# Mixture of experts on one core: token rows turned four tiles ahead, the last expert's weights split inside the expert stage

## The edit

The expert stage gets three homes each for gathered rows, split rows and result rows; rows are gathered, split and turned four tiles ahead instead of three, and a tile's turns are issued ahead of the store. The last expert's weights are no longer loaded and split ahead of the stage, but inside it, in six pieces of 128 x 512, one every third tile; the four pieces of the first late group's tokens follow, and then the twelve row tiles that are added to the early groups' results, which GpSimd now adds from SBUF instead of by accumulating DMAs. A piece is split two tiles behind its load. `slot_map` moves from the third early group into the second group's `down`, and the tables of scales are worked out there. Loops over late groups are unrolled on every engine.

```diff
-HIGH_DOWN = [[], [dn(2), gu(3), dn(3)], [gu(7), dn(7)]]
+HIGH_DOWN = [[], [dn(2), gu(3), dn(3)], []]
-LOW_DOWN = [[], [dn(1), gu(2), dn(2), gu(3)], [gu(7), dn(7)]]
+LOW_DOWN = [[], [dn(1), gu(2), dn(2), gu(3)], []]
+LAST_E = NE - 1
+PIECES = KH + KM
+        X_AHEAD = U
+        R = 3
+        LAST_AT, LOAD_STEP, SPLIT_LAG, ADD_LAG = 1, 3, 2, 8
+        X_AT = LAST_AT + LOAD_STEP * PIECES
+        ROWS_AT = X_AT + LOAD_STEP * KH
-        xrow = xb[:, 0:1024].bitcast(F16).rearrange("p (b s h) -> p b s h", b=2, s=2)
+        xrow3 = sb("xrow3", [P, H])
+        xrow = [home.bitcast(F16).rearrange("p (s h) -> p s h", s=2)
+                for home in (xb[:, 0:512], xb[:, 512:1024], xrow3[:, :])]
-        xg = area1[:, 0:1024].rearrange("p (b h) -> p b h", b=2)
+        xg = [area1[:, 0:512], area1[:, 512:1024], area2[:, 1536:2048]]
-        ysb = area2[:, :].rearrange("p (b h) -> p b h", b=U)
+        ysb = area2[:, 0:R * H].rearrange("p (b h) -> p b h", b=R)
-        ..., ps_map = ..., bank[4]
+        ..., ps_map = ..., bank[1]
 # SyncE
-            for n in range(gu(2), CHUNKS):
+            for n in range(gu(2), gu(LAST_E)):
                 load_chunk(n)
+            def load_last(n):
+                if n:
+                    sp.wait_ge(last_lo_ok, n)
+                ...   # one piece of w_gate and w_up, or of w_down, into x_piece
+            def load_row(t):
+                if t:
+                    sp.wait_ge(x_added, t)
+                ...
+                sp.dma_start(x_piece, x[t * P:(t + 1) * P, :]).then_inc(xr_in, 16)
             def turn(j, last=False):
                 for b in range(LAST if last else U):
                     i = j * U + b
-                    if not (static and i < AHEAD):
-                        store_y(i - AHEAD, (b - AHEAD) % U)
-                    if not last:
-                        turn_x(i + AHEAD, (b + AHEAD) % U, static and i + AHEAD < U)
-                    turn_h(i, b)
-                    if static and U <= i < U + 2 * KH and i % 2 == 0:
-                        load_piece((i - U) // 2)
+                    if i + X_AHEAD < TILES:
+                        turn_x(i + X_AHEAD, b, False)
+                    turn_h(i, b)
+                    if not (static and i < AHEAD):
+                        store_y(i - AHEAD)
+                    if i in range(LAST_AT, X_AT, LOAD_STEP):
+                        load_last((i - LAST_AT) // LOAD_STEP)
+                    if i in range(X_AT, ROWS_AT, LOAD_STEP):
+                        load_piece((i - X_AT) // LOAD_STEP)
+                    if i in range(ROWS_AT, ROWS_AT + LOAD_STEP * EARLY * TPG, LOAD_STEP):
+                        load_row((i - ROWS_AT) // LOAD_STEP)
 # GpSimd
-                pool.wait_ge(p_ok, t + 1)
-                nc.gpsimd.dma_start(acc[:, t, :], x[t * P:(t + 1) * P, :], accum_op=ALU.add).then_inc(x_added, 16)
+                pool.wait_ge(xr_in, 16 * (t + 1))
+                nc.gpsimd.tensor_tensor(acc[:, t, :], acc[:, t, :], x_piece, ALU.add).then_inc(x_added, 1)
 # ScalarE (VectorE alike for the low parts)
-                    if not last:
-                        x_high_e(i + AHEAD, ...)
+                    if i + X_AHEAD < TILES:
+                        x_high_e(i + X_AHEAD)
...
+                    loaded = i - SPLIT_LAG
+                    if loaded in range(LAST_AT, X_AT, LOAD_STEP):
+                        n = (loaded - LAST_AT) // LOAD_STEP
+                        act.wait_ge(last_in, 16 * (n + 1 + min(n + 1, KH)))
+                        A(last_part(n, 0), x_piece, C, scale=last_scale(n)).then_inc(last_hi_ok, 1)
...
+            x_high_e(2)
+            x_high_e(3)
             act.wait_ge(tiles_ok, 1)
-            x_high_e(2, 2, 32, 16)
 # VectorE, early groups
-                    if s == 2 * KS + 1:
-                        token_slots()
-                        chunk_scales(FIRST_SUM, CHUNKS, 4)
...
                 for n in LOW_DOWN[g]:
                     chunk_low(n)
-            tile_hots()
-            tile_scales(1)
-            tile_scales(0)
+                    if n == dn(1):
+                        token_slots()
+                        chunk_scales(FIRST_SUM, CHUNKS, 4)
+                if g == 1:
+                    tile_hots()
+                    tile_scales(1)
+                    tile_scales(0)
 # TensorE
             def down(g):
                 for m in range(KS):
-                    if m == 0 and early(g) and g == 2:
-                        pe.wait_ge(map_ok, 1)
+                    if m == KS - 1 and early(g) and g == 1:
+                        slot_map()
...
-                pe.wait_ge(p_ok, 2 * TPG)      # in slot_map
+                pe.wait_ge(h_ok, 2 * KS)
...
+                    if s == 2 * KS + 1:
+                        pe.wait_ge(map_ok, 1)
                     gate_up(s, m, g, first=s < 2)
-                    if s == 2 * KS:
-                        slot_map()
...
+                if i == T // P:                # in expert_gate_up
+                    pe.wait_ge(last_lo_ok, PIECES)
-            pe.wait_ge(lo_ok, CHUNKS)
+            pe.wait_ge(lo_ok, gu(LAST_E))
-            with pe.Fori(EARLY + 1, NG) as g:
+            for g in range(EARLY + 1, NG):
```

More of the change, by code:

```diff
@@ L248, in moe_kernel @@
         ch_in, ms_in = sems("ch_in", CHUNKS), sems("ms_in", CHUNKS)
-        x_added = sem("x_added")
+        xr_in, x_added = sem("xr_in"), sem("x_added")
         cast = sem("cast")
@@ L263, in moe_kernel @@
         p_mm, p_ok = sem("p_mm"), sem("p_ok")
-        eidx_ok, xg_in, xp_in = sem("eidx_ok"), sems("xg_in", 2), sem("xp_in")
+        eidx_ok, xg_in, xp_in = sem("eidx_ok"), sems("xg_in", R), sem("xp_in")
+        last_in, last_hi_ok, last_lo_ok = sem("last_in"), sem("last_hi_ok"), sem("last_lo_ok")
         x_go, h_go = sem("x_go"), sem("h_go")
@@ L271, in moe_kernel @@
         ehhi_ok, ehlo_ok, ey_mm, ey_ok, y_out = (sem("ehhi_ok"), sem("ehlo_ok"), sem("ey_mm"),
-                                                 sem("ey_ok"), sems("y_out", U))
+                                                 sem("ey_ok"), sems("y_out", R))
         tiles_ok = sem("tiles_ok")
@@ L304, in chunk_parts, with last_part, last_scale @@
             return st, gu_part(e, 0), gu_part(e, 1)
+        def last_part(n, part):
+            if n < KH:
+                return gu_part(LAST_E, part)[:, n * 2 * M:(n + 1) * 2 * M]
+            return dn_part(LAST_E, part)[:, (n - KH) * H:(n - KH + 1) * H]
+        def last_scale(n):
+            c = gu(LAST_E) if n < KH else dn(LAST_E)
+            return scale[:, c:c + 1]
         @block.sync
@@ L368, in _, with store_y @@
             load_x(2)
-            for n in range(gu(2), CHUNKS):
+            for n in range(gu(2), gu(LAST_E)):
                 load_chunk(n)
-            def store_y(i, b):
+            def store_y(i):
                 sp.wait_ge(ey_ok, i + 1)
-                sp.dma_start(slot_rows[bass.ds(i * P, P), :], ysb[:, b, :]).then_inc(y_out[b], 16)
+                sp.dma_start(slot_rows[i * P:(i + 1) * P, :], ysb[:, i % R, :]).then_inc(y_out[i % R], 16)
             def turn_x(i, b, first):
@@ L380, in turn_x @@
                 sp.sem_inc(x_go, 1)
[L381 removed]
+                sp.dma_start_transpose(xts[b], xrow[i % R].rearrange("p s h -> p (s h)")).then_inc(xts_in[b], 16)
             def turn_h(i, b):
@@ L386, in turn_h @@
                 sp.dma_start_transpose(hts[:, b, :, :], hrow[:, b % 2, :, :].rearrange("p s m -> p (s m)")).then_inc(hts_in[b], 16)
+            def load_last(n):
+                if n:
+                    sp.wait_ge(last_lo_ok, n)
+                if n < KH:
+                    sp.dma_start(x_piece[:, 0:M], w_gate[LAST_E, n * P:(n + 1) * P, :]).then_inc(last_in, 16)
+                    sp.dma_start(x_piece[:, M:2 * M], w_up[LAST_E, n * P:(n + 1) * P, :]).then_inc(last_in, 16)
+                else:
+                    sp.dma_start(x_piece, w_down[LAST_E, (n - KH) * P:(n - KH + 1) * P, :]).then_inc(last_in, 16)
+            def load_row(t):
+                if t:
+                    sp.wait_ge(x_added, t)
+                else:
+                    sp.wait_ge(xlo_ok, EARLY * KH + KH)
+                    sp.wait_ge(p_ok, EARLY * TPG)
+                sp.dma_start(x_piece, x[t * P:(t + 1) * P, :]).then_inc(xr_in, 16)
             def load_piece(k):
@@ L390, in load_piece @@
                     sp.wait_ge(xlo_ok, EARLY * KH + k)
+                else:
+                    sp.wait_ge(last_lo_ok, PIECES)
                 sp.dma_start(x_piece, xT_v[:, k, EARLY * GT:(EARLY + 1) * GT]).then_inc(xp_in, 16)
@@ L407, in _ @@
             turn_x(2, 2, True)
+            turn_x(3, 3, True)
             for j in range(TURNS - 1):
@@ L411, in _ @@
             for i in range(TILES - AHEAD, TILES):
-                store_y(i, i % U)
+                store_y(i)
             def late(g, first=False, last=False, first_old=None, q0=None):
@@ L425, in late @@
                     sp.wait_ge(xlo_ok, g * KH + KH)
```

(112 more changed lines are left out.)

11 lines of the change are left out of this document (4 added, 7 removed).

## The computation

```python
# x: 8 x 512 x 512 fp32 = 4096 tokens of H = 512; E = 8 experts of M = 256, K = 2 chosen per token
logits = (x @ wt.T + repeat(g @ wg.T)) / 2
topk_w, topk_idx = top_k(softmax(logits), 2)
topk_w = topk_w / (topk_w.sum(-1) + 1e-20)
y_all = (leaky(x @ w_gate[e]) * (x @ w_up[e])) @ w_down[e]        # each expert e
y = (y_all[topk_idx] * topk_w).sum(over the two)
p = leaky(x @ sw_gate) * (x @ sw_up) @ sw_down                    # shared experts, width 512
out = x + y + p
```

## The kernel as it stood

| what | value |
|---|---|
| median of 3 runs | 636.19 us (634.27 to 636.88) |
| profiled execution, its own time | 636.72 us |
| its span in the profile | 634.9 us |
| busy: PE, DVE, ACT, POOL | 586.1, 407.9, 322.3, 182.1 us |
| granted TensorE clock, mean | 0.978 |
| DMA moved | 143.68 MB, mean 226 GB/s |

### Its profile

One profiled execution on the slowest core, in us unless ns is written; L12 is line 12 of the kernel. 1 busy time (PEld: TensorE's weight loads), 2 busy tenths in 40 slices (PEclk: granted clock), 3 DMA queues, 4 the chain that ended last, 5 costly groups with the idle time before them and its releaser, 6 DMA issues.

```text
span 634.9 us, 9965 instructions
## 1 busy us (share of the span) xinstructions
PE 586.1 (92%) x2594; PEld 288.1 (45%) x2594; DVE 407.9 (64%) x895; ACT 322.3 (51%) x603; POOL 182.1 (29%) x259
## 2 busy tenths in 40 slices
PE   6999997599789779999999998999999999999997
PEld 1234635366334324444444443444444646464745
DVE  2688679638765465666666665666534868687745
ACT  3638985516455466666666665666542222222220
POOL 0000011203622122223322232222006756565500
PEclk9999999869789999999999999999999999999999
DMA  8959788864789779998999999999938696969541
GB/s 296 401 199 371 239 297 239 267 164 165 140 206 211 191 200 209 248 228 220 250 213 251 231 227 201 230 205 226 213 97 295 203 325 192 316 192 313 161 153 66
DMA packets 175563, 143.68 MB, mean 226 GB/s; under 512 B 119776, under 2 KB 136160, under 8 KB 175520
## 3 DMA queue, kind: packets, MB, share of 16 engines
q1 hardware_dynamic: 162992, 104.60, 61.9%
q0 software_dynamic: 12528, 38.54, 23.3%
HBM read 88.19 MB, written 27.00 MB: 181 GB/s over the span
## 4 chain that ended last, share of the span: by engine, by line
PE 41%; DMA 21%; DVE 18%; ACT 9%; issue 5%; SPq 5%; DVEq 0%; POOL 0%; ACTq 0%; POOLq 0%
PE bank L1171 18%; PE bank L1109 8%; PE bank L1185 7%; DMA xb<-xb 5%; DMA htx<-xb 5%; PE bank L1126 4%; DVE wexp L757 3%; DMA htx<-in_xT 2%; PE bank L1088 2%; DMA wexp<-in_xT 2%; ACT wexp L552 2%; DMA area<-in_x 2%; DVE gs_t L924 2%; DVE gs_t L922 2%; DMA out_dram<-area 1%
## 5 line engine op out<-in xcount | busy, mean ns | idle before, releaser
L1171 PE MATMUL bank<-wexp,xb 128*128 x432 | 101.5, 386 | 13.8 <-DMA xb<-xb 9.5
L1171 PE MATMUL bank<-wexp,htx 128*128 x420 | 98.0, 384 | 11.2 <-DMA htx<-xb 11.2
L1109 PE MATMUL bank<-htx,swgu 128*128 128x512 f16 x480 | 104.6, 379 | 0.0
L1185 PE MATMUL bank<-wexp,area 128*128 x426 | 103.2, 379 | 0.0
L468 POOL DMA_INDIRECT area<-in_x,idx_e x71 | 73.7, 1038 | 37.3 <-issue 31.6
L1171 PEld LDWEIGHTS bank<-wexp,xb 128*128 128x128 f16 x432 | 41.9, 99 | 69.4 <-issue 22.9
L508 POOL DMA_INDIRECT wexp<-slot_rows,idx_c x64 | 68.2, 1066 | 16.1 <-issue 13.7
L1109 PEld LDWEIGHTS bank<-htx,swgu 128*128 128x128 f16 x480 | 46.6, 98 | 56.8 <-DVE htx L804 0.5
L465 POOL COPY idx_e<-slot_tok 128x1 int32 (+1 forms) x71 | 15.3, 216 | 193.4 <-DVE xb L936 176.0
L1171 PEld LDWEIGHTS bank<-wexp,htx 128*128 128x128 f16 x420 | 40.5, 99 | 64.8 <-issue 19.3
L1109 PE MATMUL bank<-xb,swgu 128*128 128x512 f16 x288 | 65.4, 387 | 1.5 <-DVE gs_t L924 1.1
(11 more groups left out here) (154 smaller groups left out, 673.8 us busy)
## 6 DMA issues: line engine op xcount, KB each, us to landing
slot_rows<-area SPq DMA_DIRECT2D x71, 256.0 KB, 2.8
htx<-in_xT SPq DMA_DIRECT2D x6, 1024.0 KB, 7.6
area<-in_w_down SPq DMA_DIRECT2D x10, 512.0 KB, 6.0
area<-in_x SPq DMA_DIRECT2D x20, 256.0 KB, 5.6
out_dram<-area SPq DMA_DIRECT2D x20, 256.0 KB, 4.7
wexp<-in_w_gate SPq DMA_DIRECT2D x9, 512.0 KB, 5.5
wexp<-in_w_up SPq DMA_DIRECT2D x9, 512.0 KB, 7.4
wexp<-in_xT SPq DMA_DIRECT2D x4, 1024.0 KB, 13.7
```

What stands on the lines that cost most here:

```text
L1109: last = mm(ps[b][:, :], swgu[:, which, wp, k, m * P:(m + 1) * P], xhl[:, xp, k, :], start=n == 0, stop=n == 3 * KH - 1)
L1171: last = mm(ps_gu[b][:, :], xts[b][:, xp * KH + k, :], w, start=n == 0, stop=n == 3 * KH - 1)
L1185: last = mm(ps_y[b][:, :], hts[:, b, hp * KM + m, :], w, start=n == 0, stop=n == 3 * KM - 1)
```

## Expected

TensorE was taken to bound the expert stage and late groups, with a chain of loads, splits and routing ahead of the stage; 5 + 7 + 9 = 21 us off 636 us gave 615 us, between 604 and 628 us.

## Measured

Run time went down by 4.4%.

The changed kernel takes 609.73 us, the median of four runs (605.03 to 618.65), against 636.54 us before (634.27 to 637.64); the ratio is 0.9559 (0.9478 to 0.964). In a second series it took 607.32 us against 635.14 us, a ratio of 0.958 (0.948 to 0.968). The ratios and the profile shown here leave out runs that count as slow, the first profiled execution, 618.65 us, among them; the profile is the second series' (607.79 us, span 606.0 us).

A forecast was written before the change was run, and what follows sets the result against it.

The forecast's parts named there:

- The slot map, 5 us: Ahead of the stage: with the map in the second group's down product, about 5 us of TensorE's 6.93 us idle goes.
- The start of the stage, 7 us: Around the first tiles: taking the last expert's splits and the scale tables out of the chain gains 7 us.
- The stage, 9 of 18.3 us: Expert stage: more lead, turns ahead of stores and late-read pieces save 9 of 18.3 us TensorE idle, despite added traffic.
- The late groups, nothing: Late groups, bounded by TensorE: they stay as they are, no gain counted.
- The way to the other side: Stage bound by DMA engines: about 4.5 MB more costs 20 us, some 8 us gained ahead, 648 us; slower given 0.07.

## Review

### Why the prediction was right, and which terms were too small

The main cause of the measured 26.8 us: TensorE reaches the full tiles of the expert stage, which begin with its first down product, 16.1 us earlier (167.5 us instead of 183.6 us), because neither the slot map nor the last expert's splits hold it ahead of the stage. With the moves of the map and of the scale tables undone it reaches them 7.8 us later, with the splits put back ahead of the stage 7.3 us later. The stage itself is 10.9 us shorter in the executions compared, although it does more; for that, weight and token pieces must be read two tiles behind their load. With the lag put back to one tile and nothing else changed, the kernel took 641.58 us, more than the 636 us of before.

The prediction was 615 us, by three terms off 636 us.

1. *The slot map, 5 us.* The step was that ScalarE's copies of the second group's rows hold TensorE for 6.93 us, and that the move frees most of it. Right in kind, too small: the move alone, together with that of the scale tables, took the kernel before from 637.11 to 629.71 us, 7.4 us, and without both the changed kernel took 621.87 us, 12 to 15 us more than with them. In the trace TensorE's wait ahead of the map fell from 6.93 to 1.88 us. The term left out a second wait: before, TensorE also stood for 3.19 us ahead of the last quarter of the second group's down product, until VectorE had split the hidden rows. The map now runs in that gap, the wait is gone, and the third group's down product starts 8.4 us earlier (142.33 us instead of 150.73 us). A smaller part lies behind the map: before, 72 matmuls of the third group took 17.37 us there; after, 96 take 20.89 us, which is 15.7 us for 72. The granted clock was 0.91 from 134 to 151 us before and 0.99 from 120.5 to 152 us after.

2. *The start of the stage, 7 us.* The step was that the last expert's splits and the scale tables stand between the end of the early groups and the third tile. Right, in kind and nearly in size: from the third group's down product to the first one of the stage it was 32.9 us before and 25.2 us after, 7.7 us less, and with the splits put back ahead of the stage the first down product came at 174.80 us instead of 167.51 us, 7.3 us later. TensorE's two waits fell from 6.72 to 2.74 us, and the first 24 matmuls of the stage from 7.78 to 5.51 us; around them the granted clock was 0.75 from 163 to 183.6 us before and is 1.00 from 152 to 167.5 us after. The Trainium skill, in "TensorE: Matmul & The Clock Gate", Part 1, says that the throttled state is the default and that activity releases it; the trace agrees, with idle times of 4.06 and 2.66 us around these matmuls before and 0.96 and 1.78 us after. What TensorE waits for there now is the turn of the third tile's rows, which ScalarE splits only after its copies of the third group's rows. Together the two terms were 12 us and came out at 16.1 us. The three homes of rows also touch this stretch, since the third tile's rows no longer wait for a free one; no run tries them alone. With the map and the scale tables moved alone the first down product came at 179.49 us, with the whole change but the last expert's splits at 174.80 us.

3. *The stage, 9 of 18.3 us.* The step was that more lead, turns ahead of stores, and pieces read late take most of TensorE's waits, and that new traffic gives some back. The sum came out at 10.9 us, but the three means are not equal. Without the late reading there is none: at a lag of one tile ScalarE waits 5.1 us for each of ten pieces, as it waited 14.6 us for four of them before, and the time rises by 32 to 34 us. The prediction laid this loss to the queues; the traces show it on ScalarE, which waits for a piece that has not landed and makes the next tile's copies only after it. No run put the late reading alone into the kernel before, so its share of the 10.9 us is not shown. The fourth tile of lead is worth 5 to 8 us by medians, but the ranges of the runs overlap. The turns' place ahead of the store shows no worth: with the store put back ahead, the kernel took 607.75 us beside 607.32 us. The prediction named all three in one breath and could not have told them apart.

4. *The late groups, nothing.* They gained 1.9 us; no run tells which edit did it.

The way to the other side was that the DMA engines bound the stage, so that some 4.5 MB more would cost 20 us. The pieces and rows do cost something, but a fraction of it. Without the twelve rows, 3 MB, the kernel took 602.03 us beside 607.32 us, and with the six weight pieces loaded ahead of it the stage was 2.9 us shorter in the one execution of each that was compared. The step that failed in this rival is the reading of a DMA share of 1.02 as a limit: in the first 68.3 us of full tiles the changed kernel moves 253 GB/s at a share of 1.12 and TensorE is busy for 67.2 us of them.

### What to carry to other kernels

Where an engine in program order also serves the main loop, a load that it reads must have landed when its turn comes: count the landing time in loop periods (here a tile took 3.9 us, and a piece read one tile after its load cost 5.1 us of waiting, at two tiles 0.4 us) before putting work into the loop. Work taken off the chain ahead of a stage is gained in full only as far as the next link; look up which one that is (here the turn of the third tile's rows). A gain by more lead has to be checked for the next wait behind it, which here was the hidden rows' turn.

### What the runs showed that was not expected

One tile of lag was worth 32 to 34 us, more than the whole change. The time of the changed kernel scatters more than that of a steady loop should, from 604.5 to 612.4 us in seven of eight runs, with single waits of 2 to 4 us for a turned tile of hidden rows at other places each time. The scatter lies in the stage: in the changed kernel, and in the five others here that leave its start alone, the first down product came between 167.1 and 168.3 us. Twelve row tiles less took the spread of the times to 4.6 us. The slot map's 64 matmuls took 8.8 to 8.9 us in every kernel and place, with a granted clock of 0.50, the lower level (1.2 GHz), from 125 to 134 us before, and of 0.65 from 107 to 120.5 us after: the shorter wait ahead of it did not make it faster. Each of these matmuls has a weight load of its own, 138 to 172 ns long, and in the changed kernel these loads fill the stretch from 108.4 to 117.1 us completely. They are a likely limit; no run tests it.
